# Four score tiles ahead of the seventh tile's products, two more ahead of the eighth's, and the attention's buffers in another sequence

**Profile.** How to read it: one execution, slowest core, us unless ns; L and a number is a source line. 1 busy time by engine, 2 the same in 40 slices (tenths; PEclk the granted TensorE clock), 3 DMA queues, 4 the chain that set the end, 5 groups by cost and what they waited for, 6 DMA issues and landing times.

```text
span 783.3 us, 13856 instructions
## 1 busy us (share of the span) xinstructions
PE 715.5 (91%) x5077; PEld 419.8 (54%) x5085; DVE 704.8 (90%) x1408; ACT 668.6 (85%) x934; POOL 64.3 (8%) x84
## 2 busy tenths in 40 slices
PE   6699999999999999999899999999899998999685
PEld 4222685337843478335773368533684347733475
DVE  2799999999899998998989999999989999899786
ACT  4798698988989889998889979898899988999584
POOL 0101000110101001010010100010010100101000
PEclk9899999999999999999999999999999999999798
DMA  7525374245734287243861538424672428614201
GB/s 262 125 57 96 77 179 96 54 81 124 187 68 82 55 188 167 48 83 65 189 151 35 101 87 195 97 54 83 141 188 49 82 54 195 156 28 85 51 1 27
DMA packets 40979, 81.12 MB, mean 104 GB/s; under 512 B 6096, under 2 KB 23504, under 8 KB 40912
## 3 DMA queue, kind: packets, MB, share of 16 engines
q0 software_dynamic: 10368, 37.75, 23.6%
q1 hardware_dynamic: 29680, 42.29, 22.4%
q10 hardware_dynamic: 864, 0.20, 0.3%
HBM read 8.92 MB, written 4.19 MB: 17 GB/s over the span
## 4 chain that ended last, share of the span: by engine, by line
PE 52%; ACT 20%; DVE 10%; DMA 9%; issue 7%; SPq 0%; DVEq 0%; ACTq 0%; POOLq 0%
PE ps L622 10%; PE ps_rest L677 9%; PE ps_u L771 8%; DMA acc<-u_sb 8%; PE ps_u L662 7%; ACT p_sb L500 6%; ACT p_sb L494 5%; PE ps L759 4%; ACT p_sb L427 4%; PE ps L635 2%; DVE u_sb L854 2%; DVE p_sb L991 2%; PE ps L709 2%; PE ps_u L593 2%; PE ps L593 2%
## 5 line engine op out<-in xcount | busy, mean ns | idle before, releaser
L873 DVE SCALAR_TENSOR_TENSOR p_sb<-p_sb,clip_t 128x1024 f32<-128x1024 f32 x161 | 189.6, 1218 | 0.0
L427 ACT ACTIVATE p_sb<-ps 128x1024 f32<-128x1024 f32 x184 | 180.1, 1027 | 7.4 <-PE ps L635 6.6
L622 PE MATMUL ps<-q_st,k_st 128*128 128x512 f32 x434 | 134.0, 424 | 7.8 <-ACT p_sb L427 7.8
L771 PE MATMUL ps_u<-u_sb,p_sb 128*128 128x128 f32 x1024 | 124.9, 275 | 0.0
L677 PE MATMUL ps_rest<-p_sb,ones 128*32 128x512 f32 x736 | 120.4, 599 | 3.9 <-DVE p_sb L873 3.9
L622 PEld LDWEIGHTS ps<-q_st,k_st 128*128 128x128 f32 x434 | 71.7, 188 | 95.3 <-ACT p_sb L427 63.8
L771 PEld LDWEIGHTS ps_u<-u_sb,p_sb 128*128 128x128 f32 x1024 | 120.4, 192 | 1.3
L662 PE MATMUL ps_u<-p_sb,v_sb 128*32 128x512 f32 x736 | 119.7, 597 | 1.4 <-DVE u_sb L854 1.3
L494 ACT ACTIVATE p_sb<-p_sb,sd_col 128x1024 f32<-128x1024 f32 x64 | 73.2, 1143 | 21.8 <-DVE row_max L991 21.8
L759 PE MATMUL ps<-ident,p_sb 128*128 128x128 f32 x512 | 69.9, 279 | 20.7 <-ACT p_sb L500 20.1
L436 ACT ACTIVATE u_sb<-ps_rest 128x1024 f32<-128x1024 f32 (+1 forms) x72 | 66.9, 929 | 24.6 <-PE ps_rest L677 24.6
(11 more groups left out here) (125 smaller groups left out, 918.8 us busy)
## 6 DMA issues: line engine op xcount, KB each, us to landing
acc<-u_sb POOLq DMA_DIRECT2D x40, 512.0 KB, 4.5
q_st<-u_sb SPq DMA_DIRECT2D x112, 128.0 KB, 2.4
k_st<-u_sb SPq DMA_DIRECT2D x112, 128.0 KB, 2.4
xb_sb<-rows POOLq DMA_DIRECT2D x16, 512.0 KB, 5.0
xb_sb<-x_sb POOLq DMA_DIRECT2D x16, 512.0 KB, 6.1
x_sb<-in_x SPq DMA_DIRECT2D x8, 512.0 KB, 4.0
out_dram<-u_sb SPq DMA_DIRECT2D x16, 256.0 KB, 2.8
u_sb<-in_adj SPq DMA_DIRECT2D x4, 512.0 KB, 8.4
```

The costliest lines, as they stand in the source:

```text
L427: act.activation(slot(g), ps_scores(i, g)[:], ACT.Exp, scale=SCALE).then_inc(exp_ready, 1)
L622: mm = pe.matmul(ps_scores(i, g)[:, s], k_st[:, h, j * P:(j + 1) * P], q_st[:, h, s], start=True, stop=True)
L771: mm = pe.matmul(h_block(t), t_slot(t)[:, c * P:(c + 1) * P], wh[:, c * P:(c + 1) * P], start=(c == 0), stop=(c == NT - 1))
L873: dve.scalar_tensor_tensor(out=slot(g), in0=slot(g), scalar=LO, in1=clip_t[:, j, :], op0=ALU.max, op1=ALU.min).then_inc(probs_ready, 1)
```

**Starting point.**

| | us |
|---|---|
| median of 3 runs | 786.36 (785.19 to 788.17) |
| the profiled execution's own time | 785.07 |
| its span | 783.3 |
| TensorE busy (matmuls) | 715.5 (91%) |
| VectorE busy | 704.8 (90%) |
| ScalarE busy | 668.6 (85%) |
| GpSimd busy | 64.3 (8%) |
| granted TensorE clock, mean | 0.978 |

**Task.**

```python
# layer 0 (H = 4 heads, Dh = 32)
scores = clip(einsum(q, k) / sqrt(Dh), -10, 10)
scores = where(mask == 0, -10, scores)
out = layernorm((softmax(scores) @ v) @ Wo.T + bo + x) * gamma + beta
x = layernorm(x + out)
# layer 1
Wh = x @ W
e = leaky_relu(Wh @ a[:D] + (Wh @ a[D:]).T, 0.2)
h = elu(softmax(where(adj > 0, e, -inf)) @ Wh)
x = layernorm(x + h)
```

**Modification.** Before, scores 0 and 1 of the next batch stand in front of the products of second-layer tile 6, and scores 2 and 3 in front of those of tile 7. After, scores 0 to 3 stand in front of tile 6's products and scores 4 and 5 in front of tile 7's; the attention's own loop begins at tile 6. The ELU of tiles 6 and 7 moves from behind exponentials 1 and 3 to behind exponentials 3 and 5. Score tile 3 now goes to `p_sb` 3 (before: 0), tile 4 to `p_sb` 4 (before: 1) and so on round the eight buffers, so tiles 8 and 9 are those that reuse the two `t_slot` buffers that the products of tiles 6 and 7 read last, and their exponentials carry the two waits on `h_ps`.

```diff
-    EARLY = 4
+    EARLY = 6
...
             n = (P_SLOTS + g) % SLOTS
-            return p_sb[:, n, :] if n < P_SLOTS else e_sb[:, n - P_SLOTS, :]
+            return p_sb[:, (n + 3) % P_SLOTS, :] if n < P_SLOTS else e_sb[:, n - P_SLOTS, :]
...
-        TAIL_ACT = {1: ("elu", 6), 3: ("elu", 7), 26: ("out_rstd", 0)}
+        TAIL_ACT = {3: ("elu", 6), 5: ("elu", 7), 26: ("out_rstd", 0)}
...
                 if g >= SLOTS:
                     act.wait_ge(u_ready, i * NT * NH + ((g - SLOTS) // HEADS + 1) * NH)
-                elif tail and g in (E_SLOTS, E_SLOTS + 1):
-                    act.wait_ge(h_ps, i * NT - int(g == E_SLOTS))
+                elif tail and g in (E_SLOTS + 5, E_SLOTS + 6):
+                    act.wait_ge(h_ps, i * NT - int(g == E_SLOTS + 5))
...
                 for t in range(1, NT):
                     turn_p(t)
                     if t == NT - 1 and not last:
-                        scores(i + 1, 0, 0)
-                        scores(i + 1, 0, 1)
+                        for h in range(HEADS):
+                            scores(i + 1, 0, h)
                     times_wh(t - 1)
                 if not last:
-                    scores(i + 1, 0, 2)
-                    scores(i + 1, 0, 3)
+                    scores(i + 1, 1, 0)
+                    scores(i + 1, 1, 1)
                 times_wh(NT - 1)
```

**After the run.** Run time stayed within half a per cent, down by 0.42%.

The changed kernel takes 783.05 us (median, 780.92 to 784.64), the kernel before 785.7 us in the same comparison. The ratio is 0.9958, with a 95% interval of 0.9947 to 0.9968: 3.3 us faster (2.5 to 4.2). The profiled execution took 783.0 us; its span is 781.2 us, against 783.3.

The account below looks back on a forecast made before the run. The prediction took VectorE to set the end of each attention, so only its wait at the seven boundaries counted: 786.36 - 2.2 = 784.2 us, range 780.8 to 786.6.

Parts of the forecast that it names:

- what VectorE's wait was worth: At the seven batch boundaries, VectorE's idle time before tile 2's clip would go: 0.31 us each, 2.2 us in all.
- what TensorE's wait was worth: At the seven boundaries, first column sums start about 1.0 us earlier; 7 us, giving 779.4, only if TensorE set the end.
- the term: VectorE's wait of 0.31 us before tile 2's clip, 2.2 us over seven boundaries, subtracted from 786.36 us.
- nothing hangs on TensorE: At the attention's end, a TensorE 1 us ahead only waits later for VectorE, whose work is not reduced; no gain counted.
- the buffers' sequence only moves two waits: Two waits move from tiles 3 and 4 to tiles 8 and 9, long after the products they wait for; no term.
- its risk: Tile 7's ELU later than VectorE's join: some 0.7 us idle per boundary, 789.2 us; the join had over 1 us spare.

**Why the prediction was right on the time, and which of its steps failed.**

The cause of the measured gain: VectorE, which is busy without a gap through the whole attention, no longer waits for the exponential of the third score tile (tile 2) at the seven batch boundaries, and TensorE, whose chain through the column sums was nearly as long, comes 0.85 us earlier at the same boundaries, so that it doesn't take the gain back. The shortest batch in the profile went from 92.30 to 91.85 us; seven such gains are 3.2 us, and the kernel went from 785.7 to 783.05 us (ratio 0.9958, 0.9947 to 0.9968, which is 3.3 us). Both halves were tried: with 0.5 us of work added on VectorE the shortest batch took 92.38 us, and with TensorE's first sums delayed by 0.92 us it took 92.25 us. Either alone undoes the gain.

- The prediction said that the change is worth what VectorE's wait was worth, not what TensorE's wait was worth. Right by the numbers: VectorE's idle time in front of those clips went from 2.2 us to 0.0, and TensorE's 0.85 us at each boundary (the prediction put it at 1.0), which would have been 6 us, was not seen.
- It took 0.31 us a boundary for that wait, 2.2 us in all, and so 784.2 us. Of the 1.1 us between that and the measured 783.05, 0.7 are the starting time (786.36 us then, 785.7 in the comparison). The rest is that the term was too small. A batch became 0.45 us shorter. A clip lasts 1.22 us in its row, but three clips in one group take 3.50 us, 1.14 us from start to start: the next clip overlaps the last one by 0.08 us. A clip that has to wait loses that overlap too, so a wait of 0.32 us cost 0.40. By the Trainium skill, Perfetto Trace Analysis, section Optimizing Scalar/DVE Operations, half of the access overhead in a profiled instruction overlaps with the next one, about 60 ns for VectorE on SBUF; the overlap of some 80 ns in this trace is of that order. The remaining 0.05 us was not traced further.
- It said that nothing hangs on TensorE, as an earlier TensorE would only wait for VectorE. This step was wrong. In the kernel before, the exponential of score tile 12, which ScalarE runs behind the logarithm of TensorE's sums, ended only about 0.1 us before its clip. VectorE could not have used more than that. With TensorE held back by 0.92 us, tile 2's wait stayed away and a wait of 0.21 us stood at tile 12, and the batch was as long as before the change. With half of that delay (0.46 us) the batch stayed at 91.85 us: in the changed kernel exponential 12 ends 0.54 us before its clip (median of seven). The sum held because the change moved both chains; the argument for it saw only one, so that part was luck. The page of the kernel before had the hint: the chain that ended last lay on TensorE for 52% of the span and on VectorE for 10%, although VectorE had no idle row between its wait at tile 2 and the end of the attention.
- It said that the buffers' sequence only moves two waits. Right as far as it went: alone it gave a ratio of 1.0001 (0.999 to 1.0011). But the new order depends on it: with the new order and the old sequence exponential 4 waited 2.41 us for the eighth products and the kernel took 798.59 us.
- It named as its risk that tile 7's ELU comes too late for VectorE's join. That didn't happen; VectorE has no wait there. At one boundary of the changed kernel that ELU ended at 221.03 us and the join began at 221.86, so 0.8 us were to spare, where the prediction had over 1.
- Of the two moves of score tiles, the first one alone (four tiles, without the two) made the kernel slower, 790.98 us, with waits of 0.33, 0.28 and 0.20 us at tiles 4, 8 and 12. TensorE's first sums start 0.73 us later there than before the change, exponential 12 ends 9.9 us after them as in every trace, and a batch is 0.64 us longer. So it is the chain through TensorE that sets the end there, and not tile 4's late exponential.

**What to carry to other kernels.**

Where an engine is busy but for one wait, removing that wait is worth its length and the lost overlap, but only until the next chain behind it binds: look for the smallest distance between a producer's end and its consumer's start on that engine before summing up a gain. The chain of waits may name one of two nearly tied engines; a delay of known length on each of them, in two sizes, shows the slack of both. A new order of instructions and the buffers that it needs are one change: each half alone was useless or harmful here.

**What the runs showed of the hardware.**

Some batches are longer than the shortest one of the same kernel by up to 1.25 us (93.10 against 91.85) without any difference in the code. In the changed kernel the same 1 us of the second layer, in two batches, shows one of these; the windows view has busy times by engine, then the granted TensorE clock (1.00, then 0.50), the DMA share and GB/s:

```profile
554.00:555.00 1.00, 1.00 (x9) 0.85 (x8) 1.00 (x2) 0.82 (x1) 0.00 (x0) 1.00 0.82 180
646.00:647.00 1.00, 1.00 (x4) 0.76 (x4) 1.00 (x2) 0.73 (x1) 0.00 (x0) 0.50 0.92 205
```

The same eight transposes (L739) took 1.09 us at 2.4 GHz and 1.91 us at 1.2 GHz, where the clock stayed for some 3 us:

```profile
554.15 1.09 PE L739 MATMUL ps_rest<-ident,sd_col 128*128 128x128 f32 x8
646.42 1.91 PE L739 MATMUL ps_rest<-ident,sd_col 128*128 128x128 f32 x8
```

Ahead of both TensorE had run the same 16 small products in 1.95 us; up to the end of those its rows are alike, and nothing in them tells the two batches apart. Counted from the start of those products, TensorE reaches the products behind the stretch (L702) 1.20 us later in the slow one (6.55 against 5.35 us), which is all that this batch is longer than the other (93.10 against 91.92). Batches in which these transposes took 1.3 us or more are in six of the eight traces, in changing places; another long batch (92.99 against 92.38 us, in the run with more work on VectorE) has them at 1.09 us and no stretch of a lowered clock, and what makes it long was not traced. This is why batches were compared by their shortest.
